# SyncE issues a tick's loads ahead of its stores

### Which function is being tuned?

```python
x = _layernorm(x + _L0_gnn_ref(x, src, dst, ...))            # attention over edges, gated skip
x = _layernorm(x + _L1_gnn_ref(x, edge_index, edge_weight, ...))  # max over pooled messages
x = _layernorm(x + _L2_gnn_ref(x, edge_index, edge_type_9, ...))  # sum of messages into a GRU
x = _layernorm(x + _L3_gnn_ref(x, edge_index, ...))          # two rounds of attention with self loops
```

### Which lines change?

In the loop over the ticks on SyncE, the dense load, the mask loads and the edge loads come ahead of the store of the gathered rows (a0), the dense store and the edge store. The dense load moves from the end of the tick's list to a place ahead of the mask loads, and the store of the gathered rows moves ahead of the dense store. Every issue keeps its own waits.

```diff
             for t in range(-3, NT):
-                if t >= 0:
-                    if t - 1 in started and started[t - 1] // ND == L31:
-                        dense_x3_load(started[t - 1])
-                    for name, u, k in steps_at(t, (2,)):
-                        if name == "b3.1":
-                            edge_x3_load(u)
-                    if t - 3 in started:
-                        dense_store(started[t - 3])
-                    for name, u in tails_at(t):
-                        if name in INTO:
-                            sp.wait_ge(*s[name]["out"].at(u))
-                            sp.dma_start(edge_rows(tables[INTO[name]], u, N), eo[u % 2]
-                                         ).then_inc(e_stored.of(u), 16)
-                    for name, u, k in steps_at(t, (0,)):
-                        if name == "a0":
-                            sp.wait_ge(*gathered_d.at(u))
-                            sp.dma_start(edge_rows(xd0, u, 0), exd[u % 4]).then_inc(xd0_stored.of(u), 16)
+
+                if t - 1 in started and started[t - 1] // ND == L31:
+                    dense_x3_load(started[t - 1])
+                for name, u, k in steps_at(t, (2,)):
+                    if name == "b3.1":
+                        edge_x3_load(u)
+                if t + 2 in started:
+                    dense_load(started[t + 2])
                 for name, u, k in steps_at(t + 1, (0,)):
                     if name in QUICK:
                         mask_load(name, u)
...
                     if name not in QUICK:
                         mask_load(name, u)
                         edge_loads(name, u)
-                if t + 2 in started:
-                    dense_load(started[t + 2])
+                if t >= 0:
+                    for name, u, k in steps_at(t, (0,)):
+                        if name == "a0":
+                            sp.wait_ge(*gathered_d.at(u))
+                            sp.dma_start(edge_rows(xd0, u, 0), exd[u % 4]).then_inc(xd0_stored.of(u), 16)
+                    if t - 3 in started:
+                        dense_store(started[t - 3])
+                    for name, u in tails_at(t):
+                        if name in INTO:
+                            sp.wait_ge(*s[name]["out"].at(u))
+                            sp.dma_start(edge_rows(tables[INTO[name]], u, N), eo[u % 2]
+                                         ).then_inc(e_stored.of(u), 16)
```

### What does the profiler show before the change?

One profiled execution on the slowest core, in us unless ns is written; L12 is line 12 of the kernel. 1 busy time (PEld: TensorE's weight loads), 2 busy tenths in 40 slices (PEclk: granted clock), 3 DMA queues, 4 the chain that ended last, 5 costly groups with the idle time before them and its releaser, 6 DMA issues.

```text
span 4216.2 us, 65317 instructions
## 1 busy us (share of the span) xinstructions
PE 3512.9 (83%) x21452; PEld 2712.6 (64%) x21452; DVE 2880.7 (68%) x5211; ACT 2125.2 (50%) x4915; POOL 2099.1 (50%) x2218
## 2 busy tenths in 40 slices
PE   4999995778888798888799987777777888998997
PEld 4888885766666665555455554446766666886776
DVE  5666656666766677777677774455557887777897
ACT  2555553455555576655455543334434444664454
POOL 5666667777300164666445554445760000772566
PEclk8999997899999999999999998898778999998999
DMA  3444453333333465444344444345764565885453
GB/s 100 138 142 138 138 122 57 73 105 112 114 111 110 134 195 150 129 136 137 113 113 128 131 121 123 113 117 175 210 186 146 170 175 159 256 254 163 119 147 111
DMA packets 598038, 587.50 MB, mean 139 GB/s; under 512 B 70851, under 2 KB 431955, under 8 KB 597668
## 3 DMA queue, kind: packets, MB, share of 16 engines
q1 hardware_dynamic: 541260, 496.96, 39.2%
q0 software_dynamic: 56448, 86.36, 8.6%
HBM read 381.07 MB, written 206.27 MB: 139 GB/s over the span
## 4 chain that ended last, share of the span: by engine, by line
PE 50%; DVE 19%; ACT 8%; issue 7%; POOL 7%; DMA 6%; SPq 2%; DVEq 0%; ACTq 0%; POOLq 0%
PE psum L714 25%; PE psum L698 6%; DMA xr<-table 5%; POOL kept L601 5%; PE psum L702 3%; DVE agg L1678 3%; DVE xo L1602 2%; DVE dsm L1582 2%; PE psum L767 2%; PE psum L811 2%; DVE mid L1722 1%; PE psum L769 1%; PE psum L770 1%; POOL dsm L618 1%; DVE esm L1582 1%
## 5 line engine op out<-in xcount | busy, mean ns | idle before, releaser
L601 POOL DMA_INDIRECT kept<-table,row_at x784 | 799.4, 1020 | 1001.5 <-DMA table<-eo 779.8
L1582 DVE TENSOR_REDUCE dsm<-xo 128x4 f32<-128x512 f32 x490 | 333.6, 681 | 393.7 <-ACT xo L1252 393.5
L1252 ACT ACTIVATE xo<-psum 128x512 f32<-128x512 f32 x490 | 291.7, 595 | 468.0 <-PE psum L714 388.3
L698 PE MATMUL psum<-ident,xr 128*128 128x128 f32 x1960 | 322.1, 290 | 158.0 <-DMA xr<-table 128.5
L1602 DVE TENSOR_TENSOR xo<-psum,dsm 128x512 f32<-128x512 f32 x490 | 336.9, 688 | 135.9 <-ACT dsm L1197 78.1
L702 PE MATMUL psum<-split,ones_bf 128*128 128x512 bf16 x637 | 257.0, 403 | 203.5 <-DVE xT L1637 74.2
L698 PEld LDWEIGHTS psum<-ident,xr 128*128 128x128 f32 x1960 | 245.3, 150 | 238.0 <-DMA xr<-table 156.5
L714 PE MATMUL psum<-wt,xT 128*128 128x128 f32 x2352 | 396.9, 297 | 0.0
L714 PEld LDWEIGHTS psum<-wt,xT 128*128 128x128 f32 x2352 | 372.7, 213 | 18.6 <-issue 3.6
L1205 ACT COPY xT<-psum 128x512 f32<-128x512 f32 x490 | 281.0, 573 | 55.7 <-PE psum L698 55.6
L678 POOL DMA_INDIRECT out_x<-kept,end_at x196 | 197.6, 1008 | 181.2 <-DVE kept L1609 121.2
(11 more groups left out here) (334 smaller groups left out, 9271.0 us busy)
## 6 DMA issues: line engine op xcount, KB each, us to landing
table<-xo SPq DMA_DIRECT2D x392, 256.0 KB, 2.1
xr<-table SPq DMA_DIRECT2D x392, 256.0 KB
exd<-table SPq DMA_DIRECT2D x294, 256.0 KB, 4.6
table<-eo SPq DMA_DIRECT2D x196, 256.0 KB
x<-table SPq DMA_DIRECT2D x147, 256.0 KB
mask<-same_row SPq DMA_DIRECT2D x245, 128.0 KB
xr<-in_x SPq DMA_DIRECT2D x98, 256.0 KB
out_x<-xo SPq DMA_DIRECT2D x98, 256.0 KB, 2.3
```

Source lines behind the costliest of these rows:

```text
L601: gp.indirect_dma_start(out=kept[:, G * u + j, :], out_offset=None, in_=table, in_offset=bass.IndirectOffsetOnAxis(ap=rows_at[:, G * u + j ...
L698: last = te.transpose(bank[:, j * P:(j + 1) * P], rows_in[:, j, :], ident[:, :])
L1252: sc.activation(flat(xo[gd % 3]), banks[sum_bank(gd)], ACT.Square, scale=INV_ROOT).then_inc(d["sq"].sem, 1)
L1582: ve.tensor_reduce(to, squares, AX, ALU.add).then_inc(signal.sem, 1)
```

### What were the times without the change?

| | before |
|---|---|
| time, median of 3 runs | 4212.15 us (4211.98 to 4218.58) |
| the profiled execution: its own time, its span | 4218.03 us, 4216.2 us |
| busy: PE, PEld | 3512.9 us (83%), 2712.6 us (64%) |
| busy: DVE, ACT, POOL | 2880.7 us (68%), 2125.2 us (50%), 2099.1 us (50%) |
| mean granted TensorE clock | 0.947 |
| copies | 587.50 MB, mean 139 GB/s |
| chain that ended last | PE 50%, DVE 19%, ACT 8%, issue 7%, POOL 7%, DMA 6% |

### What happened to the run time?

The median is 4110.78 us (4108.01 to 4113.91, 5 runs) against 4212.15 us (4209.53 to 4226.25, 5 runs). The profiled execution's span is 4112.1 us, 104.1 us shorter than the one before, with a mean granted TensorE clock of 0.958 against 0.947.

The account below looks back on a forecast made before the run. TensorE sets the pace in most passes, but a loop through SyncE does in the second half of e2. Saving 50 us there and about 4 us elsewhere gives 4212 - 54 = 4158 us, range 4115 to 4208.

Parts of the forecast that it names:

- e2: A pass of the kernel: a loop through SyncE sets the pace in its second half; 50 us to be saved.
- The place and the mechanism: Second half of e2: the xr load stands in SyncE's queue behind a store that waits for VectorE, and TensorE waits.
- The 4 us for the other passes: Passes other than e2: about 4 us saved, since they hardly wait for xr.
- the 73.5 us of waiting for xr: Whole e2 pass: TensorE waits 73.5 us for xr, 34 times; most of it should go.
- 50 us for the pass: Pass e2: 50 us saved, counted below 62 us because other waits between engines close part of the gap.
- TensorE's 310.63 us of work in the second half: Second half of e2: 310.63 us busy of 400; as busy as the first half, it would take 338 us.
- Ahead of that tick's stores, a tick earlier: SyncE's tick: the dense load, put first, is issued some 8 us earlier, which covers a landing of 5.28 us.
- The way to a slower time: 147 ticks: mask load holds a dense store until the scan, 0.25 us each, so 4249 us; chance of slower 0.08.

### Why the prediction had the direction right and the size too small

**Main cause, shown.** In pass e2 the copy that brings a dense unit's rows (xr) was the last issue of SyncE's tick: behind the wait for the edge result eo, the edge store and three more copies (a mask, the edge types, the edge rows). In 19 such ticks between 2540 and 2860 us it left 2.0 to 2.4 us after the edge store and landed 4.80 to 7.35 us later, while TensorE was ready for it 5.62 us after the edge store in every one of them (2649.44 against 2643.82 us in the tick that the prediction read). TensorE stood idle for the difference. Two more waits, of 5.7 and 5.3 us, lie at the end of the pass, where no such copies are in front and TensorE was ready 2.4 and 2.0 us ahead of the edge store. In the 361 us of the pass where the dense units are of L30 (2539.6 to 2900.5 us, called the L30 stretch below) this comes to

```profile
PE psum L698 <- DMA xr<-table: 58.4, 21, 5.7
```

Behind 13 of these 21 waits TensorE turned xr at half its clock (four transposes in 1.11 to 1.12 us, 0.60 us without a wait). After the change it does not wait for xr in the pass at all, and 100.0 of the 104.1 us between the two spans are saved inside this pass. With the dense load alone moved ahead of the stores, everything else as before, the kernel took 4111.75 us, ratio 0.9746, against 4110.78 us, ratio 0.9748, with the full change.

**The place and the mechanism were right.** The prediction named the second half of e2, the queue behind the store that waits for VectorE, and the 73.5 us of waiting for xr.

**The 4 us for the other passes were right by luck.** The prediction's reason was that the other passes hardly wait for xr. Outside e2 the traces do differ by only 104.1 - 100.0 = 4.1 us, less than the 16.7 us by which runs of the kernel before differ among themselves. But the reason does not hold. From the end of e2 to the 420th dense unit (2900.5 to 3470.6 us) TensorE of the kernel before waited for xr almost as long as the forecast gain of e2:

```profile
PE psum L698 <- DMA xr<-table: 47.7, 30, 4.3
...
PE psum L698 <- ACT xT L1205: 10.4, 6, 3.9
```

In the kernel after, from 2799.5 to 3366.6 us, this wait is gone too, and another stands in its place:

```profile
PE psum L699 <- ACT xT L1206: 48.6, 36, 2.7
...
PE psum L699 <- DMA xr<-table: 1.2, 1, 1.2
```

The stretch is 570.1 us long before and 567.1 us after. TensorE does not set the pace where this wait lies: all but 1.0 us of it falls between 2901 and 3200 us, and there the chain of the kernel before lies mostly in GpSimd's gathers (kept, L601).

```profile
by line: POOL kept L601 59.6%; issue 19.8%; PE psum L714 3.3%; PE psum L698 2.3%; DVE dsm L1582 1.6%; DMA kept<-table,row_at 1.4%; ACT xo L1252 1.0%; DVE xo L1602 0.9%; DMA xr<-table 0.9%; DVE ew L1869 0.8%; PE psum L702 0.8%; PE psum L954 
```

**The term that was mis-sized: 50 us for the pass, measured 100 us.** The prediction said 4158 us in all, 54 us less. It held TensorE's 310.63 us of work in the second half fixed and asked only how far the idle time could shrink. The whole pass in the two kernels, columns: stretch, length, busy us and instructions of PE, PEld, DVE, ACT and POOL, granted clock, share of the DMA engines, GB/s:

```profile
2067.40:2900.50 833.10, 696.49 (x2867) 419.43 (x2867) 523.86 (x818) 349.61 (x585) 410.31 (x453) 0.94 0.42 121
```

```profile
2066.40:2799.40 733.00, 656.20 (x2823) 398.14 (x2867) 522.21 (x817) 349.06 (x585) 409.36 (x453) 0.98 0.48 137
```

Idle time fell from 136.6 to 76.8 us, by 59.8 us, somewhat more than the 50 us counted. But the work itself shrank as well, by 40.3 us of busy time, which the prediction put at nothing. The granted clock in the pass rose from 0.94 to 0.98, and in the L30 stretch from 0.90 to 0.98. The trace after lacks 44 matmul records; in the kernel with all loads ahead of the stores but the dense load last of them, whose trace lacks none, the busy time of the pass is 658.8 us, so 37.7 us less. The row with a clock of 0.91 for the second half was in the prediction's own windows and was not used. The slow matmuls are those behind the wait, here in the L30 stretch. Before:

```profile
L936 PE MATMUL psum<-agg,wt 128*128 128x512 f32 x42 | 31.9, 853 | 0.2 <-ACT mid L1341 0.2
...
L698 PE MATMUL psum<-ident,xr 128*128 128x128 f32 x141 | 28.5, 336 | 59.4 <-DMA xr<-table 58.4 <-ACT xT L1205 1.0
```

After:

```profile
L937 PE MATMUL psum<-agg,wt 128*128 128x512 f32 x42 | 22.3, 613 | 0.3 <-ACT mid L1342 0.3
L699 PE MATMUL psum<-ident,xr 128*128 128x128 f32 x141 | 22.1, 280 | 3.6 <-ACT xT L1206 3.6
```

The transposes of xr fell from 336 to 280 ns on average, the matmuls that sum the edge result (agg, L936) from 853 to 613 ns, while those of the same size on the lines that read agg at L714 and exT at L933 stayed at 592 to 593 ns.

**That the low clock followed from the idle time was tested.** With SyncE's order left as it was and 16 transposes of the identity put into TensorE's wait in 26 ticks, the granted clock in the L30 stretch rose from 0.90 to 0.98 and the kernel took 0.9943 of its time, 24 us less, though the load was as late as ever. About 10 us of the added work did not fit into the waits, so the 24 us are less than the clock gives back. As an estimate from these figures, some 30 to 40 us of the 101 us are clock, and the rest is the wait itself. The Trainium skill, in "TensorE: Matmul & The Clock Gate" under "HAM oscillation — how this bites in real kernels", describes a kernel in which waits for copies let the clock fall and every tile starts slow; the trace agrees in part, with 1.12 us for four transposes after a wait of 2.95 us and 0.60 us after none, but at 8 of the 21 waits the transposes behind took only 0.66 to 0.68 us.

**"Ahead of that tick's stores, a tick earlier" was enough, and nearly all of the gain came without it.** With the dense load put behind both stores and only ahead of the mask, type and edge loads, the kernel took 4115.16 us, ratio 0.9739 (0.9723 to 0.9756), though no load passes a store. With all loads ahead of the stores but the dense load behind the three others it took 4108.1 us, ratio 0.9718 (0.9701 to 0.9734), on the same chip. The 7 us between them are in line with 10.6 us of waiting for xr at the end of the pass, where TensorE is ready before the edge store goes out. With the dense load last of all but the three copies moved away from in front of it, the kernel took 4111.65 us, ratio 0.9741. So in the ticks that cost most, it took both delays to make the load late, the store's wait and the three copies; with either out of the way it lands in time, but for 1.4 us in the whole L30 stretch.

The three copies cost more than their 1.6 us of issue. Behind them xr landed in 4.80 to 7.35 us. In the L30 stretch of the kernel with the dense load last of all but the copies moved away, the loads right behind the edge store landed in 2.78 to 3.98 us, by the semaphore updates in its trace. With the three copies issued right behind such a load they took 2.79 to 5.99 us, early enough in nearly every tick. The kernel with the copies moved away was forecast at 4160 us for want of this second part. The Trainium skill, in "DMA: Bandwidth & Descriptors" under "Two DMAs through the same engine are not ordered", says that within one queue of a DMA engine transfers start in order and are pipelined; the landings agree, though how the 16 engines shared them was not measured here.

**The way to a slower time did not come.** The prediction's worry was that a mask load, now ahead of the dense store, would hold it until the scan. SyncE's wait ahead of mask loads did rise, from 13.2 to 48.8 us, and 93.0 us of waiting ahead of edge loads are new (0.8 us before). Neither shows in the time: with masks and edge loads left behind the stores the kernel took 4111.75 us, ratio 0.9746, against 4110.78 us, ratio 0.9748, with them ahead.

**What stays open.** What ends the loop of a tick of e2 now is TensorE and VectorE in turn (edge gates, scan, result); no run took that apart. The split of the 101 us between clock and wait is rough: the added transposes take 1.9 us in each of their ticks, whatever the length of the wait, and left 26.6 us of waiting for xr in the L30 stretch. Why the clock fell behind 13 of the waits and not behind the other 8 was not tested.

### What carries over to other kernels?

On an engine that issues copies in order, look at what stands in front of the load that the pacing engine asks for next: a wait for a late result, and copies that are not urgent. Compare issue plus landing with the time until the load is asked for; here a few microseconds of reordering were worth nearly as much as a tick of prefetch. Where TensorE waits often and the granted clock is low, cost the work behind the waits at the lower clock: here removing the wait gave that back too. And price a wait by the chain of its own stretch: in e2 75.1 us of waiting for xr were worth 100 us, while behind it 47.7 us of the same wait were worth 3 us, where GpSimd's gathers made up most of the chain.

### What did the runs show of the hardware that was not expected?

In a stretch of 361 us with 21 waits of 1.4 to 5.7 us the granted clock was 0.90: four transposes took 1.11 us behind a wait of 1.71 us and 0.66 us behind others of 2.52 and 2.92 us, so the length of one wait alone did not decide it. And adding 352 transposes to TensorE made the stretch 21.1 us shorter.
